# A causal-attention layer on one core: masking by 64-row matmuls, and the row-maximum pass of one batch beside the exponential pass of another

### Which function is being tuned?

```python
def _L0_attn_ref(x, w_qkv, b_qkv, w_o, b_o):
    qkv = x @ w_qkv + b_qkv
    qkv = qkv.reshape(B, S, H, 3 * hd).transpose(0, 2, 1, 3)
    q, k, v = jnp.split(qkv, 3, axis=-1)
    ...
    q = q * cos + rotate_half(q) * sin
    k = k * cos + rotate_half(k) * sin
    logits = jnp.einsum('bhqd,bhkd->bhqk', q, k) / math.sqrt(hd)
    logits = jnp.where(causal, logits, jnp.float32(-9000000000000000.0))
    score = jax.nn.softmax(logits, axis=-1)
    attn = jnp.einsum('bhqk,bhkd->bhqd', score, v)
    attn = attn.transpose(0, 2, 1, 3).reshape(B, S, D)
    return attn @ w_o + b_o

# _L0_ffn_ref: weight rounded to -1, 0 or 1 times its mean absolute value, x @ w.T + bias
x = x + _L0_attn_ref(_layernorm(x), ...)
x = x + _L0_ffn_ref(_layernorm(x), ...)
```

### Which lines change?

The mask matmul over 128 rows becomes two over 64 rows, in the half of the array in which its fill's scores run: the mask has 64 rows, repeated in both halves, and a shifted identity puts it on query rows 0 to 63 (first call, all 128 columns of the diagonal block) and on rows 64 to 127 (second call, the last 64 columns). `scores` and `scores_t` become `session`, which issues by turns a matmul of batch a's scores in one half and one of batch b's transposed scores in the other; for that scoret_fill swaps its halves. All twelve score fills of a batch now stand in one turn (before, the last four stood in the next turn, ahead of the values and between them and the output transpose), and the lists of the other engines are rearranged. The transposes of the maxima go to a bank of scoret_ps in place of pv_ps. The operands of the bias matmul of the q/k projection are stretched from 33 rows to 128.

```diff
-C_TAB, C_ID, C_MASK, C_END = 0, T * TAB, T * TAB + P, T * TAB + 2 * P
+HALF_Q = P // 2
+C_TAB, C_ID, C_MASK, C_SHIFT = 0, T * TAB, T * TAB + P, T * TAB + 2 * P
+C_END = C_SHIFT + P + HALF_Q
...
-            r, octet, m = n % 2, n // (FILLS // 2), n % (FILLS // 2) // 2
+            r, octet, m = 1 - n % 2, n // (FILLS // 2), n % (FILLS // 2) // 2
...
@@ GpSimd turn @@
             def turn(z, a, b, c):
-                do(c, causal, 3)
-                do(c, causal, 4)
                 do(a, low_parts, pool, 0)
-                do(c, causal, 5)
                 do(z, deviation)
+                do(first(z), fill_constants)
                 do(c, deviation2)
                 do(b, causal, 0)
                 do(c, add_bias2)
                 do(b, causal, 1)
                 do(b, causal, 2)
+                do(z, rope_sum, pool, 0)
+                do(b, causal, 3)
                 do(b, add_bias)
-                do(first(z), fill_constants)
-                do(z, rope_sum, pool, 0)
+                do(b, causal, 4)
+                do(b, causal, 5)
...
@@ ScalarE @@
-                nc.scalar.copy(max_t[:], pv_ps[0:2 * H, 0:S]).then_inc(maxt_made, 1)
+                nc.scalar.copy(max_t[:], scoret_ps[0][0:2 * H, 0:S]).then_inc(maxt_made, 1)
...
@@ ScalarE turn @@
             def turn(z, a, b, c):
-                do(c, exps, 4)
                 do(first(a), high_value_weights)
-                do(a, high_parts, 0)
-                do(c, o_copy, 0)
-                do(c, exps, 5)
                 do(a, high_parts, 1)
                 do(c, o_copy, 1)
                 do(a, qkt_copy, 0)
...
                 do(first(z), high_bias)
                 do(first(z), high_weights, 1)
                 do(b, max_t_copy)
-                do(c, attn_t_copy)
                 do(a, qkt_copy, 1)
                 do(a, qkt_copy, 2)
+                do(c, attn_t_copy)
                 do(a, qkt_copy, 3)
                 do(a, qkt_copy, 4)
                 do(a, qkt_copy, 6)
...
                 do(b, exps, 0)
                 do(b, exps, 1)
                 do(b, exps, 2)
+                do(c, xn2_t_copy)
                 do(b, exps, 3)
-                do(c, xn2_t_copy)
+                do(z, high_parts, 0)
+                do(b, exps, 4)
+                do(b, o_copy, 0)
+                do(b, exps, 5)
...
@@ VectorE turn @@
             def turn(z, a, b, c):
+                do(b, split_maxima)
+                do(z, first_statistics)
                 do(a, low_parts, dve, 1)
-                do(b, maxima, 5)
-                do(c, normalise_attention, 0)
-                do(b, split_maxima)
-                do(c, normalise_attention, 1)
                 do(a, v_copy)
-                do(z, first_statistics)
                 do(z, first_normalise)
                 do(first(z), low_weights, 0)
+                do(c, normalise_attention, 0)
+                do(c, normalise_attention, 1)
                 do(a, qkt_copy, 5)
-                do(c, residual)
                 do(first(z), masks)
                 do(first(z), low_weights, 1)
                 do(first(z), low_bias)
+                do(c, residual)
                 do(z, xn_low)
                 do(c, second_normalise)
                 do(a, maxima, 0)
...
                 do(z, rope_sum, dve, 1)
                 do(a, maxima, 3)
                 do(first(b), ternary_copy)
+                do(a, maxima, 4)
                 do(c, output)
-                do(a, maxima, 4)
+                do(a, maxima, 5)
                 do(first(z), low_value_weights)
                 do(first(z), ternary_sum)
...
@@ TensorE @@
-            def scores(a, m):
-
-                if m == 0:
+            def score_mask(a, n, lower):
+
+                r, _, pairs, keys = score_fill(n)
+                rows = slice(ROWS * r, ROWS * (r + 1))
+                heads = score_ps[r][:].rearrange("p (h k) -> p h k", k=keys)
+                if lower:
+                    mm(heads[:, :, keys - HALF_Q:keys], shift_bf[rows, 0:P], mask_bf[rows, 0:len(pairs), 0:HALF_Q],
+                       start=False, stop=False, skip_group_check=True)
+                else:
+                    mm(heads[:, :, keys - P:keys], shift_bf[rows, HALF_Q:HALF_Q + P], mask_bf[rows, 0:len(pairs), :],
+                       start=True, stop=False, skip_group_check=True)
+
+            def score(a, n, i):
+
+                r, t, pairs, keys = score_fill(n)
+                rows = slice(ROWS * r, ROWS * r + PROD)
+                u, last = pairs[i], i == len(pairs) - 1
+                made = mm(score_ps[r][:, i * keys:(i + 1) * keys], q_t[a.slot][rows, u, t * P:(t + 1) * P],
+                          k_t[a.slot][rows, u, 0:keys], start=False, stop=last, skip_group_check=True)
+                if last:
+                    made.then_inc(score_done, 1)
+
+            def score_t(b, n, i):
+
+                r, t, pairs = scoret_fill(n)
+                width = S - t * P
+                rows = slice(ROWS * r, ROWS * (r + 1))
+                u = pairs[i]
+                made = mm(scoret_ps[n % 2][:, i * width:(i + 1) * width],
+                          k_t[b.slot][rows, u, t * P:(t + 1) * P],
+                          q_t[b.slot][rows, u, t * P:S], start=True, stop=True)
+                if i == len(pairs) - 1:
+                    made.then_inc(scoret_done, 1)
+
+            def session(a, b, m):
+
+                if a and m == 0:
                     wait_qkt_evacuated(pe, a, 7)
                     wait_qkt_evacuated(pe, a, 5)
+                if b and m == 0:
+                    wait(pe, max_rows[b.slot], b.slot_count(32, 32))
                 for n in (2 * m, 2 * m + 1):
-                    r, t, pairs, keys = score_fill(n)
-                    wait(pe, max_done, a.count(FILLS, n - 1))
-                    dst = score_ps[r]
-                    diagonal = dst[:].rearrange("p (h k) -> p h k", k=keys)[:, :, keys - P:keys]
-                    mm(diagonal, ident_bf[:], mask_bf[:, 0:len(pairs), :], start=True, stop=False,
-                       skip_group_check=True)
-                    rows = slice(ROWS * r, ROWS * r + PROD)
-                    for i, u in enumerate(pairs):
-                        last = mm(dst[:, i * keys:(i + 1) * keys], q_t[a.slot][rows, u, t * P:(t + 1) * P],
-                                  k_t[a.slot][rows, u, 0:keys], start=False, stop=u == pairs[-1],
-                                  skip_group_check=True)
-                    last.then_inc(score_done, 1)
+                    many, many_t = len(score_fill(n)[2]), len(scoret_fill(n)[2])
+                    if a:
+                        wait(pe, max_done, a.count(FILLS, n - 1))
+                        score_mask(a, n, False)
+                    if b:
+                        wait(pe, exp_done, b.count(FILLS, n - 1))
+                        score_t(b, n, 0)
+                    if a:
+                        score_mask(a, n, True)
+                    for i in range(max(many, many_t)):
+                        if a and i < many:
+                            score(a, n, i)
+                        if b and i + 1 < many_t:
+                            score_t(b, n, i + 1)
 
             def maxima_transpose(b):
                 wait(pe, max_split, b.count(1, 1))
                 if b.c > 0:
-                    wait(pe, attn_made, b.count(2, 0))
+                    wait(pe, exp_done, b.count(FILLS, 0))
                 for t in range(T):
-                    last = nc.tensor.transpose(pv_ps[0:2 * H, t * P:(t + 1) * P].bitcast(F32R),
+                    last = nc.tensor.transpose(scoret_ps[0][0:2 * H, t * P:(t + 1) * P].bitcast(F32R),
                                                max_parts[:, t].rearrange("p r w u -> p (r w u)"), ident_r[:])
                 last.then_inc(maxt_ps, 1)
 
-            def scores_t(b, m):
-
-
-                if m == 0:
-                    wait(pe, max_rows[b.slot], b.slot_count(32, 32))
-                for n in (2 * m, 2 * m + 1):
-                    wait(pe, exp_done, b.count(FILLS, n - 1))
-                    r, t, pairs = scoret_fill(n)
-                    width = S - t * P
-                    rows = slice(ROWS * r, ROWS * (r + 1))
-                    for i, u in enumerate(pairs):
-                        last = mm(scoret_ps[r][:, i * width:(i + 1) * width],
-                                  k_t[b.slot][rows, u, t * P:(t + 1) * P],
-                                  q_t[b.slot][rows, u, t * P:S], start=True, stop=True)
-                    last.then_inc(scoret_done, 1)
-
             def values(b, g):
 
                 wait(pe, causal_done, b.count(FILLS, GROUP_FILLS[g]))
                 wait(pe, v_made, b.count(1, 1))
-                if g == 0:
-                    wait(pe, maxt_made, b.count(1, 1))
+                if g == 0 and b.c > 0:
+                    wait(pe, attn_made, b.count(2, 0))
                 if g == 2:
                     wait(pe, o_made[0], b.count(1, 1))
```

(60 more changed lines are left out.)

### What did one profiled run look like?

The page is one execution under the profiler, slowest core; times in us unless marked ns, Lnnn a source line. Parts: engine busy times, 40 slices in busy tenths (PEclk is TensorE's granted clock), DMA queues, the critical chain, the costliest instruction groups (busy, mean ns, idle before and its releaser), DMA issues.

```text
span 274.8 us, 5793 instructions
## 1 busy us (share of the span) xinstructions
PE 252.3 (92%) x1968; PEld 182.0 (66%) x1968; DVE 178.4 (65%) x396; ACT 124.6 (45%) x244; POOL 109.1 (40%) x195
## 2 busy tenths in 40 slices
PE   0495999999999999999999999999999999989875
PEld 0154757766877687768776877687768776656533
DVE  1938588699777677767776677667776776430241
ACT  2403522737454655465546554655465543264100
POOL 2422140266147514751475147514751473066030
PEclk9997997999999999999999999999999999995997
DMA  6930000000000100010001000100000000000101
GB/s 213 289 130 0 2 1 0 7 0 2 7 0 2 39 7 0 2 38 4 1 0 38 4 1 0 38 4 1 0 34 7 2 0 31 16 0 0 41 0 38
DMA packets 6105, 6.88 MB, mean 25 GB/s; under 512 B 427, under 2 KB 5675, under 8 KB 6092
## 3 DMA queue, kind: packets, MB, share of 16 engines
q1 hardware_dynamic: 5804, 5.92, 6.6%
q10 hardware_dynamic: 288, 0.79, 0.7%
HBM read 4.34 MB, written 2.10 MB: 23 GB/s over the span
## 4 chain that ended last, share of the span: by engine, by line
PE 84%; DVE 9%; POOL 2%; DMA 2%; issue 1%; ACT 1%; POOLq 0%
PE a_ps L807 16%; PE score_ps L875 15%; PE c_ps L941 11%; PE pv_ps L922 9%; PE score_ps L871 8%; PE scoret_ps L900 7%; PE a_ps L858 4%; PE score_ps L858 4%; PE c_ps L773 3%; DVE xn L547 2%; DMA xs<-in_L_attn_x 2%; PE c_ps L932 2%; PE score_ps L790 1%; PE a_ps L773 1%; PE a_ps L828 1%
## 5 line engine op out<-in xcount | busy, mean ns | idle before, releaser
L494 ACT ACTIVATE probs<-scoret_ps 128x512 f32<-128x512 f32 x96 | 52.5, 603 | 46.8 <-PE scoret_ps L900 46.5
L671 DVE TENSOR_REDUCE neg_max<-score_ps 128x2 f32<-128x512 f32 (+1 forms) x96 | 62.7, 684 | 14.0 <-PE score_ps L875 13.9
L395 POOL TENSOR_SCALAR_AFFINE_SELECT probs<-probs 128x256 f32<-128x256 f32 (+1 forms) x96 | 47.1, 509 | 22.0 <-ACT probs L494 21.2
L875 PE MATMUL score_ps<-k_t,q_t 48*128 48x128 f32 (+1 forms) x256 | 53.1, 307 | 0.0
L385 POOL TENSOR_SCALAR rstd<-mean_var 128x2 f32<-128x2 f32 x17 | 3.3, 192 | 114.4 <-DVE mean_var L556 114.4
L875 PEld LDWEIGHTS score_ps<-k_t,q_t 48*128 48x128 f32 x256 | 35.4, 185 | 16.4 <-issue 9.7
L900 PE MATMUL scoret_ps<-q_t,k_t 64*128 64x256 f32 (+1 forms) x256 | 37.3, 306 | 0.4 <-ACT probs L494 0.4
L871 PE MATMUL score_ps<-mask_bf,ident_bf 128*128 128x256 bf16 (+1 forms) x96 | 30.5, 317 | 0.7 <-DVE neg_max L671 0.3
L900 PEld LDWEIGHTS scoret_ps<-q_t,k_t 64*128 64x128 f32 x256 | 27.2, 192 | 5.1 <-issue 3.4
L922 PE MATMUL pv_ps<-probs,v 128*32 128x128 f32 (+1 forms) x512 | 27.1, 343 | 0.4 <-POOL probs L395 0.4
L485 ACT CAST q_t<-a_ps 128x512 fp32r<-128x512 f32 x16 | 9.3, 582 | 29.8 <-PE a_ps L858 29.8
(11 more groups left out here) (109 smaller groups left out, 468.6 us busy)
## 6 DMA issues: line engine op xcount, KB each, us to landing
xs<-in_L_attn_x SPq DMA_DIRECT2D x8, 256.0 KB, 7.3
out_y<-xs SPq DMA_DIRECT2D x8, 256.0 KB, 2.2
wqkv<-in_L_attn_w_qkv ACTq DMA_DIRECT2D x2, 384.0 KB, 4.7
qkv_bias<-in_L_attn_b_qkv SPq DMA_DIRECT2D x1, 384.0 KB, 7.3
wo<-in_L_attn_w_o SPq DMA_DIRECT2D x1, 256.0 KB, 7.1
wf<-in_L_ffn_weight SPq DMA_DIRECT2D x1, 256.0 KB, 7.9
q_t<-max_t SPq DMA_DIRECT2D x16, 16.0 KB
const<-in_consts SPq DMA_DIRECT2D x1, 176.0 KB, 5.0
```

What stands on the lines that cost most here:

```text
L395: nc.gpsimd.affine_select(out=blk, in_=blk, compare_op=ALU.is_ge, fill=0.0, base=0, pattern=[[0, blk.shape[1]], [1, P]], channel_multiplie ...
L494: nc.scalar.activation(probs[n // 6][:, n % 6, :], scoret_ps[n % 2][:], ACT.Exp).then_inc(exp_done, 1)
L671: nc.vector.tensor_reduce(neg_max[:, t, r, pairs.start:pairs.stop], score_ps[r][:].rearrange("p (h k) -> p h k", k=keys), AX.X, ALU.max, n ...
L875: last = mm(dst[:, i * keys:(i + 1) * keys], q_t[a.slot][rows, u, t * P:(t + 1) * P], k_t[a.slot][rows, u, 0:keys], start=False, stop=u == ...
```

### How fast was the old version?

| | us |
|---|---|
| median of 3 runs | 276.05 (276.04 to 277.17) |
| the profiled execution's own time | 276.57 |
| span of the profiled execution | 274.8 |
| TensorE matmul busy (PE) | 252.3 (92%) |
| VectorE busy (DVE) | 178.4 (65%) |
| ScalarE busy (ACT) | 124.6 (45%) |
| GpSimd busy (POOL) | 109.1 (40%) |

### What was expected?

TensorE bounds the steady turn, busy 27.57 of 27.59 us. Score work falls 3.1 us per turn; two waits of about 1 us each leave about 1 us per turn, 8 us in all: 268 us, range 259 to 278.

### Faster or slower?

The edit cost 3.0% of the run time.

The changed kernel takes 285.65 us (median of 10 runs, 279.96 to 289.09), the kernel before 275.37 us (median of 10, 271.63 to 277.17). The ratio is 1.0305, with a 95% interval of 1.0211 to 1.0400: 3% slower. It compares only executions within 1.5% of the fastest of their kernel: six of the changed kernel's took 279.96 to 283.80 us at a mean granted clock of 0.962 to 0.975, the eight others 285.15 to 289.09 us at 0.938 to 0.957, and the profiled one (287.36 us, span 285.3 us, clock 0.944) is of the latter.

What follows compares the result with a forecast made beforehand.

Steps and rivals of the forecast that it cites:

- The step on TensorE's work: Score work of both passes in a steady turn: from 11.4 us to 8.2, 3.1 less per turn.
- Both prices: Score work per turn on TensorE, priced at 11.4 us before the change and 8.2 us after it.
- the waits, put at 2 us a turn: TensorE's new waits: about 1 us for maxima in sessions 3 and 4, another 1 us at the turn's start.
- the middle of the turn: Sessions 3 and 4: with only two score banks, TensorE waits for VectorE's maxima, about 1 us.
- each of three waits: Turn's start without score cover: query transposes, attention transpose and first projection each wait some tenths, another 1 us.
- The rival: Turn's end: exponentials, high parts, low parts and transposes in series; waits exceed 3.1 us per turn, 281 us; slower 0.16.

### Why was the prediction wrong?

**What made it slower.** The pairing did its part: at full clock TensorE's work per turn fell from 27.57 to 24.8 us. What turned it into a loss is the order that came with it. With the same pairs and masks but every list in the old order the kernel took 259.43 us, against 285.65 for the change and 275.37 before. So the pairing is not the cause; what came with it is, and that is the rearrangement of the lists, with another bank for the maxima's transposes and longer bias operands beside it. It cost 0.7 us in each steady turn and 5.9 us in the turn in which the pipeline fills (26.5 us before, 32.5 after, and 25.2 with the pairs in the old order).

One part of it is enough for a loss: the move of the last four score fills of a batch. They used to stand in the next turn, ahead of and between the values, where they gave TensorE work while the other engines made the next operands, and let VectorE make four of the maxima outside the dense run of sessions. With only those fills moved in TensorE's list (and with them the places of the sessions and of the linear layer) the kernel of 259.43 us took 294.88 us: TensorE's work was almost equal, 24.93 against 24.56 us a turn, and its idle time went from 0.49 to 4.4 us, half of it waiting for maxima. Of the 4.4 us, 0.71 belong to that run alone, where VectorE kept a list that no longer fitted. The change itself adapts the other lists and idles 3.4 us a turn; how much of that is the four fills and how much the other moves was not separated.

**The step on TensorE's work was right.** I had forecast 3.1 us less work per turn, from 11.4 us of score work to 8.2. By busy time it fell 2.7 us, and 3.0 us in the kernel with the pairs in the old order. Both prices were too high by about 1 us: by their starts the six sessions after, at 1.35, 1.42, 0.91, 1.16, 1.19 and 0.91 us, take 6.9, and the score work before comes to about 10.6 us (an estimate: the turn less the starts of everything else in it). So the two errors largely cancelled. No cost of the half-wide masks can be seen.

**The term that failed: the waits, put at 2 us a turn.** They are 3.4 us. For the middle of the turn, where VectorE must read two banks while TensorE fills the next two, I had 1 us. The trace has 0.55 and 0.59 us there, and about 0.26 more inside a session: the right place and nearly the right size. But the reason was only half seen. Two maxima take VectorE 1.3 us and TensorE makes two narrow fills in 0.90, as forecast; besides, the rotary sum between the maxima doubled, from 0.75 to 1.49 us. Another 0.16 us for maxima stands earlier. For the turn's start I had written "some tenths" for each of three waits, 1 us in all. It is 0.99 for the key parts, 0.36 for the attention, 0.57 for the copied keys and 0.20 at issue, 2.1 us. I had priced each wait alone. They are one knot: VectorE splits the maxima, takes statistics, makes low parts, copies the values' operand, normalises and only then does the attention, in one list and back to back from 130.93 to 136.3 us, while TensorE has nothing of its own to put in between. Making the low parts earlier moved the wait rather than removing it: TensorE waited 1.7 us for the attention in place of 0.36, and the kernel took 298.13 us.

**A cost that was not in the sum: VectorE beside GpSimd.** The new lists put VectorE's rotary sum and the low part of the maxima beside steps of GpSimd, and they took 1.49 us in place of 0.75 and 0.75 in place of 0.19. The first stands just ahead of the maxima behind the wait of 0.59 us, the second in the chain to the key parts, ahead of the wait of 0.99. By these rows up to 1.1 us of the 3.4 could come from it (an estimate, 0.59 and 0.56), more than the 0.7 us by which the turn is longer. In the kernel of 259.43 us the rotary sum also took 1.35 us, and TensorE did not wait behind it. No run moved GpSimd's steps alone, so this share is not shown.

(The Trainium skill, "TensorEngine Tiling (Array Packing)", Performance Considerations, PSUM Bottleneck, says in its own words "Tiling speeds up TensorE but not PSUM evacuation", and advises to read the banks with both ScalarE and VectorE. The trace agrees: the engine that reads the score banks, VectorE, is the one whose maxima TensorE waits for in 1.3 of the 3.4 us.)

**The term that was left out: the turn in which the pipeline fills.** The prediction multiplied a steady turn by eight. From the third batch's input transpose to the fourth's, the changed kernel takes 32.5 us against 26.5 before: 5.9 us, more than what the five next turns lose together (5 times 0.7). There VectorE has the ternary weights to make as well, TensorE waits 1.52 and 1.23 us for maxima, and the granted clock falls to 0.50, the 1.2 GHz level, from about 62.3 to 75 us. With zeros multiplied in those waits the clock stayed full and that turn took 29.1 us, so in these two executions about 3.3 us of the 5.9 went with the clock, and the rest is waits. The sum to the last output in the profiled executions of both kernels: 1.1 us by the third batch, 5.9 in that turn, 3.5 in five steady turns, 0.6 back in the tail, 9.9 in all (281.44 against 271.53 us). The profiled execution of the changed kernel, 287.36 us, is one of its slower ones, and with the zeros the kernel took 282.40 to 287.15 us, no clear gain; so the 3.3 us is what this execution lost there, and that every one does is not shown.

**The rival was right in the main.** It said that the waits might outgrow the gain of 3.1 us because exponentials, high parts, low parts and transposes stand in series at the turn's end, with 281 us. The waits at the turn's start, 2.1 of 3.4 us, are of that kind; maxima and the filling turn stand beside them. Its chance of 0.16 was too low: the gain and the waits were two numbers of the same size, the gain read from rows and the waits guessed, and a guess of 2 us with no chain walked through should have had a spread wider than the 1 us between it and the loss.

**What stays open.** How much of the loss belongs to the second part of the move, that all twelve score fills and all twelve transposed fills share the same six sessions, was not separated from taking the four fills away from the turn's start. The swapped bank for the maxima's transposes and the longer bias operands were not tried alone; the kernel in which only the four fills moved, and which has neither, was slow without them. Nor was it tried to keep VectorE's rotary sum and its split of the maxima clear of GpSimd.

### What carries over to other kernels?

When TensorE is the only full engine, work that stands in an odd place is often cover: list what each engine must do during it before moving it, and make a denser use of the array where the calls already stand, in the same order; here that alone gave 6%. Price waits by walking the whole in-order list of the engine that feeds the next operand, not one wait at a time. When a list is rearranged, also look at which steps of VectorE and GpSimd come to run side by side: here two of them grew by 0.74 and 0.56 us. A steady turn times the number of turns leaves out the filling turns, in which extra idle time can cost as wait and, in some executions, as clock.

### What did the runs show of the hardware?

- Matmuls in different halves of the array really overlap, also across different operands and types: a 64x256 mask in bf16 and a 64x256 transposed score started at the same time (120.21 us), and two narrow fills with four transposed matmuls took 0.90 us against 1.28 for two narrow fills alone before.
- The first matmul after a switch takes longer to its successor, but which switch is not shown. Before, the 128x512 mask that starts at 133.20 us takes 0.32 us to the first score matmul, although two like matmuls of 512 columns stand 0.23 us apart; after, from the 64x512 mask at 145.28 to the next call of the same half (145.51) it is 0.23:

```profile
133.52 0.66 PE L875 MATMUL score_ps<-k_t,q_t 48*128 48x128 f32 x4
...
135.80 0.39 PE L807 MATMUL a_ps<-wqk_l,xn_h 128*128 128x512 f32 x1
136.03 0.40 PE L807 MATMUL a_ps<-wqk_h,xn_l 128*128 128x512 f32 x1
```

  The 0.09 us may be the price of going from 128 to 64 rows. But the pair before also goes from bf16 to fp32, which the pair after does not, and before, at 125.42 us, the first matmul of the value projection takes 0.20 us to the second where later ones stand 0.12 apart, though the transposes ahead of it use all 128 rows as well. The Trainium skill, "TensorEngine Tiling (Array Packing)", Key Properties, states that changing the tiling mode drains the array, while changing only the tile does not. The 0.09 us would fit that, but no run here separates it.
- Some of VectorE's steps took up to four times as long while GpSimd was at work. The low part of the maxima, 128x32 elements, took 0.19 us in all eight batches before, and in the changed kernel 0.61 to 0.75 us in the turns from 73 to 216 us, where it ran beside GpSimd's low parts, and 0.19 us at 45.91 and 244.21 us, where it did not. The rotary sum took 1.49 us for two beside GpSimd's rotary sum, 2.04 beside that and an addition in the kernel with only four fills moved, and 1.35 beside the masking of probabilities in the paired kernel in the old order. Before, where that masking overlapped it for only 0.43 us, it took 0.75.
- A turn with 3.4 us of idle time in seven pieces of at most 1 us kept the full clock; turns with a piece of up to 1.7 us had a mean of 0.94, with the clock at 0.50 for about 3 us behind that piece. But the paired kernel in the old order also had 0.94 in two of five turns, with 0.5 us idle in each, so the longest wait alone does not decide. Its time there, 26.54 us against 25.05, shows what such a dip costs: 1.5 us a turn. What makes it dip there was not found.
